# TensorE's recurrent loop: 512 steps in its body, two turns, head at slot 168

## The edit

TensorE's loop body is written out for 16 blocks in place of 4, so its code is four times as long, and the loop turns 2 times in place of 8. The slot of the loop's head moves from 220 to 168. What is computed, its order on TensorE and the loops of the other engines stay as they are.

```diff
-        MIX_END, HEAD = 32, 220
+        MIX_END, HEAD, PE_BLOCKS = 32, 168, 16
...
-                with nc.Fori(0, NBLK // XS, engines=[mybir.EngineType.PE], hint_back_edge=True,
+                with nc.Fori(0, NBLK // PE_BLOCKS, engines=[mybir.EngineType.PE], hint_back_edge=True,
                              head_slot={mybir.EngineType.PE: HEAD}) as r:
-                    for blk in range(XS):
-                        n = XS * r + blk
+                    for blk in range(PE_BLOCKS):
+                        n = PE_BLOCKS * r + blk
                         for s in range(TB):
                             t = n * TB + s
                             ahead = KC + 1 + s // KC
...
```

## The computation

```python
# x: (8, 1024, 512)
mid = gelu(x @ base_down + (x @ a2) @ b2.T)      # a1, b1, a2, b2: rank 8 per batch row, from cond
x = x + (x + mid @ base_up.T + (mid @ b1) @ a1.T)
xz = x @ Wx + b                                  # (8, 1024, 2048)
def step(carry, xz_t):                           # 1024 times, each needs the h of the last
    prev_h, prev_c = carry
    z = xz_t + prev_h @ Wh
    ai, af, ao, ag = split(z, 4, axis=1)
    next_c = sigmoid(af) * prev_c + sigmoid(ai) * tanh(ag)
    next_h = sigmoid(ao) * tanh(next_c)
    return (next_h, next_c), next_h
return x + hs
```

## The kernel as it stood

| what | value |
|---|---|
| median of 3 runs | 3943.57 us (3942.65 to 3944.64) |
| the profiled execution | 3946.02 us |
| its span | 3943.7 us, granted TensorE clock 0.993 |
| PE busy | 3857.5 us, 98% of the span |
| DVE busy | 3023.9 us, 77% |
| ACT busy | 1748.7 us, 44% |
| share of PE in the chain that ended last | 86% |

### Profiler output for the unedited kernel

The page is one execution under the profiler, slowest core; times in us unless marked ns, Lnnn a source line. Parts: engine busy times, 40 slices in busy tenths (PEclk is TensorE's granted clock), DMA queues, the critical chain, the costliest instruction groups (busy, mean ns, idle before and its releaser), DMA issues.

```text
span 3943.7 us, 182462 instructions
## 1 busy us (share of the span) xinstructions
PE 3857.5 (98%) x74624; PEld 2739.7 (69%) x74624; DVE 3023.9 (77%) x15235; ACT 1748.7 (44%) x8338; POOL 274.1 (7%) x283
## 2 busy tenths in 40 slices
PE   6999999999999999999999999999999999999998
PEld 3677777777777777777777777777777777777775
DVE  6577777777777777777777777777777777777776
ACT  0144444444444444444444444444444444444443
POOL 1000000000000000000000000000000000000001
PEclk8999999999999999999999999999999999999999
DMA  9411111111111101111111111111111111111111
GB/s 362 152 27 28 31 32 30 30 27 32 28 31 32 30 24 32 30 30 32 30 27 30 30 32 30 30 30 28 28 32 33 27 32 27 28 31 32 30 30 29
DMA packets 139945, 162.41 MB, mean 41 GB/s; under 512 B 24248, under 2 KB 94904, under 8 KB 137968
## 3 DMA queue, kind: packets, MB, share of 16 engines
q1 hardware_dynamic: 138384, 149.57, 14.1%
q10 hardware_dynamic: 704, 1.12, 0.1%
q0 software_dynamic: 32, 0.07, 0.0%
HBM read 65.13 MB, written 17.30 MB: 21 GB/s over the span
## 4 chain that ended last, share of the span: by engine, by line
PE 86%; DVE 5%; ACT 4%; issue 1%; POOL 0%; SPq 0%; ACTq 0%; DMA 0%; POOLq 0%; DVEq 0%
PE bank L869 47%; PE bank L858 23%; PE bank L799 6%; PE bank L830 6%; DVE zt L1048 2%; ACT bank L953 2%; PE bank L804 1%; PE bank L835 1%; ACT gt L967 1%; DVE z L1054 1%; DVE arena L1082 1%; DVE parts L1060 1%; ACT os L972 1%; DVE h_st L1090 1%; PE bank L785 0%
## 5 line engine op out<-in xcount | busy, mean ns | idle before, releaser
L869 PE MATMUL bank<-wh_hi,h_st 128*32 128x256 f16 x32768 | 1866.2, 274 | 21.0 <-DVE h_st L1090 4.0
L869 PE MATMUL bank<-wh_lo,h_st 128*32 128x256 f16 x32768 | 1856.3, 273 | 4.6 <-issue 4.6
L967 ACT ACTIVATE gt<-z 128x64 f32<-128x64 f32 x2048 | 514.0, 251 | 2024.5 <-DVE z L1054 2024.5
L1048 DVE STREAM_TRANSPOSE zt<-bank 128x256 f32<-128x256 f32 x2048 | 922.5, 450 | 351.2 <-PE bank L869 347.9
L858 PE MATMUL bank<-wx_m,arena 128*128 128x512 f32 x2056 | 1155.7, 644 | 0.0
L869 PEld LDWEIGHTS bank<-wh_hi,h_st 128*32 128x32 f16 x32768 | 870.7, 96 | 307.8 <-DVE h_st L1090 210.2
L953 ACT ACTIVATE bank<-arena,turn_mask 128x256 f32<-128x256 f32 x2050 | 945.3, 461 | 45.9 <-DVE arena L1136 45.9
L869 PEld LDWEIGHTS bank<-wh_lo,h_st 128*32 128x32 f16 x32768 | 879.1, 97 | 13.2
L1060 DVE SCALAR_TENSOR_TENSOR parts<-gt 128x32 f32<-128x32 f32 x2048 | 395.0, 193 | 244.1 <-ACT gt L967 244.1
L1054 DVE TENSOR_TENSOR z<-zt 128x64 f32<-128x64 f32 x2048 | 457.4, 223 | 35.2
L1075 DVE TENSOR_TENSOR h_st<-os,tc 128x16 f16<-128x16 f32 x2048 | 357.1, 174 | 161.2 <-ACT tc L978 161.2
(11 more groups left out here) (126 smaller groups left out, 1482.3 us busy)
## 6 DMA issues: line engine op xcount, KB each, us to landing
arena<-arena SPq DMA_DIRECT2D x1040, 64.0 KB, 2.0
arena<-in_L_cond_W_dram SPq DMA_DIRECT2D x16, 2048.0 KB, 13.3
arena<-in_x_dram SPq DMA_DIRECT2D x144, 128.0 KB, 3.2
out_dram<-arena SPq DMA_DIRECT2D x264, 64.0 KB, 1.7
wx_m<-in_L_cond_Wh_dram SPq DMA_DIRECT2D x4, 1024.0 KB, 15.3
arena<-in_L_cond_Wx_dram SPq DMA_DIRECT2D x4, 1024.0 KB, 9.9
arena<-in_L_cond_b_dram ACTq DMA_DIRECT2D x1, 1024.0 KB, 5.6
arena<-in_L_cond_W_dram SPq DMA_DIRECT2D x1, 1024.0 KB, 8.3
```

What stands on the lines that cost most here:

```text
L869: mm = nc.tensor.matmul(z_bank[n_half][32 * q:32 * q + 4 * NB, 0:256], h_st[:, parity, kb, :], wh_v[part][:, kb, :, q, 64 * n_half:64 * n_ ...
L967: nc.scalar.activation(gt[half][:, 0:8, :], z[half][:], ACT.Tanh, scale=gate_s).then_inc(gt_ok[half], 1)
L1048: nc.vector.transpose(zt[half][:].rearrange("p a b -> p (a b)"), z_bank[half][:, 0:256]).then_inc(zt_ok[half], 1)
```

## Timing with the edit

The edit hardly moved the run time (-0.18%).

The changed kernel takes 3936.28 us (median of 20 runs, 3934.86 to 3938.55) against 3943.27 us (20 runs) of the kernel before: ratio 0.9982, 95% interval 0.9976 to 0.9988, which is 4.7 to 9.5 us less; the medians differ by 6.99 us.

A forecast was written before the change was run, and what follows sets the result against it. TensorE was taken to bound the loop. Six back edges fewer save 5.7 us and the new slot 0.4 us at the last: 3943.57 - 5.7 - 0.4 = 3937.5 us, range 3935 to 3940.5.

The forecast's parts named there:

- An edge costs about 0.95 us, seven cost about 6.7: At TensorE's loop back edges: mean issue wait 0.66 us plus some 0.3 us beside it, seven edges about 6.7 us.
- the named wait: TensorE's wait called "issue" in the profile, in the first step of a turn: 7 times, 4.6 us together.
- The wait is the fetch of the block behind the head's: Shortly after the branch, TensorE lacks instructions: the next code block, reached 36 slots after the head at slot 220, is awaited.
- One edge stays, and the new slot takes 0.4 us off its price: Six edges go, 5.7 us; at the last, 88 slots in place of 36 cover the fetch, 0.4 us less.
- 3937.5 us, 6.1 less: Whole kernel: the end moves by the full sum, 3943.57 - 5.7 - 0.4 = 3937.5 us, 0.15% less.
- The strongest way to the other side, code falling behind inside the long body: Inside the body: one 0.66 us wait in each of 32 blocks costs 21 us, near 3958 us; slower by over 0.2%: 0.07.

## Afterwards

### Why the prediction was right

The main cause, shown by the runs: before, TensorE stood still behind each of its loop's seven back edges, because the block of code that follows the head's block was not there when TensorE reached it. These seven stops cost 6.45 us; after the change one is left and costs 0.27 us. The same eight turns of 128 steps with the head at slot 0, so that a full block of 256 slots lies between it and the first boundary, cost 0.03 us in seven edges and gave the same ratio, 0.9982. So it is the stops that cost time, not the turns.

- **An edge costs about 0.95 us, seven cost about 6.7.** Right: 0.65 to 1.22 us, 6.45 together. Two edges and the mean of the named wait gave the size; reading the named wait alone (4.6 us) would have lost a third of it.
- **The wait is the fetch of the block behind the head's.** Right. With the long body and the head left at slot 220 the remaining stop stood after the same seven matmuls; with eight turns and the head at slot 236 it moved ahead of the recurrence's first matmul, and at slot 168 behind the 33rd, with the time left on the stop down to 0.29 us. In each TensorE went on 2.6 to 3.3 us after the head's first matmul.
- **One edge stays, and the new slot takes 0.4 us off its price.** Right in direction, too small in size: with the long body, the edge costs 1.28 us at slot 220 and 0.27 at slot 168, so the slot is worth 1.0 us.
- **3937.5 us, 6.1 less.** The kernel took 3936.28. The edges gave 6.18 us less by the two traces, the medians 6.99 less, with an interval of 4.7 to 9.5. That the sum met the traces so closely is in part luck: six edges fewer with the head left at slot 220 gave 5.17 us where 5.7 was forecast, the new slot 1.0 where 0.4 was, and the two misses cancelled. The profile after also had ordinary steps 0.003 us shorter (127 took 465.25 us in place of 465.68). In four other profiles they took 465.4 to 465.5 us whether the body had 128 or 512 steps, so this part is not shown to be the change's.
- **The strongest way to the other side, code falling behind inside the long body**, did not come: there is no "issue" wait in the loop after.
- **What the prediction did not see:** the slot also sets where the last block boundary lies ahead of the branch. With the body of 128 steps and the head at slot 168 the kernel took 3956.93 us against 3945.23, for TensorE stood still before each head, 15.5 us in seven steps; the branch itself took 2.4 to 2.9 us there in place of some 0.36. At the first edge the last packet came 0.73 us before the head was due, and the head ran 2.75 us after that packet. With the body of 512 steps and the same slot it came 3.62 us before the head, and nothing stopped. So the two parts of the change are no sum: the slot alone is +11.7 us, the long body alone -5.2, both -7.0. The new slot is good only together with the new length.

The Trainium skill, "Runtime: NRT & Kernel Launch", section "Instruction fetch mechanics", says that the sequencer brings in code block by block in sequence, mostly hidden, and that a taken branch to a block that it does not hold waits for a fetch. The traces agree in both: no wait inside a body of 512 steps, and waits of 2.0 to 2.9 us before the head where the packet was late (128 steps, head at slot 168 or 128).

Open: when the packet of the tail (the code between the last block boundary and the branch) is asked for. With the body of 512 steps and the head at slot 128 it came 3.19 us before the head and the kernel took 3938.76 us; with the body of 128 steps and the head at slot 168 it came 0.73 us before the head was due. I had counted 98 slots of tail in both and expected a stop of 2.0 to 2.5 us in each; by the trace's instructions the tails have 115 and 103 slots. The runs do not say why these 12 slots shift the request by 2.4 us and more.

### What to carry to other kernels

In a loop whose code comes in anew in every turn (here some 74 packets for 128 steps), compare the steps before and behind a back edge with an ordinary step: the named wait is only part of the price. Before unrolling further to have fewer edges, move the head within its fetch block. Two stretches count: from the head to the end of its block, and from the last block boundary to the branch (the tail). In the first TensorE needs work for some 3 us (here it went on 2.6 to 3.3 us after the head), and the packet asked for in the tail must come some 3 us before the head (heads that waited ran 2.6 to 3.2 us after it). Whenever the body's length changes, both stretches change, so look at both again.

### What the runs showed of the hardware that was not expected

- A back edge can be free: 0.03 us for seven edges, with bodies of 128 steps and the head at slot 0. The branch's hint was armed there, as in every run; none was made without it.
- From a packet of code in the trace to the first instruction that had waited for it passed 2.2 us at the least (1104.85 to 1107.04 in the kernel before), and 2.6 to 3.2 us at the heads that came late.
- At the edge of each of these kernels the trace shows one packet 2.6 to 3.9 us before the head's first matmul and the next only 0.3 to 1.1 us after it: the block behind the head was not brought in ahead of the branch.
- A stop can cost more than its own length: behind 4 of the 14 stops before a head (with 128 steps and the head at slot 168 or 128) TensorE's granted clock fell to the lower level, 0.50, and the step that followed took 5.07 to 6.48 us. In the loops of the other six kernels it stayed at 1.00.
